# A routed feed-forward moved from a stage of its own to the steps of the two attentions around it

### Which function is being tuned?

```python
x = x + tanh(g_xattn[0]) * masked_causal_attention(ln(x), ctx)      # stage 0
x = x + tanh(g_ffn[0])   * ternary_linear(ln(x))                    # stage 1
x = x + tanh(g_xattn[1]) * attention_one_key_head(ln(x), ctx)       # stage 2
x = x + tanh(g_ffn[1])   * quantised_mlp_with_lora(ln(x))           # stage 3
x = x + tanh(g_xattn[2]) * relative_attention(ln(x), ctx)           # stage 4
x = x + tanh(g_ffn[2])   * routed(ln(x))                            # stage 5, below
x = x + tanh(g_xattn[3]) * attention(ln(x), ctx, mask)              # stage 6, 16 heads
x = x + tanh(g_ffn[3])   * experts(ln(x))                           # stage 7, 32 experts

def routed(x):                                # one sample: 128 x 256
    probs = softmax(x @ gate_w.T)             # 10 choices, 8 true and 2 null
    weights, selected = top_k(probs, 2)
    tw = weights * (selected < 8)
    nw = tw / where(tw.sum(-1) > 0, tw.sum(-1), 1)
    ew = einsum('tk,tke->te', nw, one_hot(selected, 8))
    z = einsum('td,erd->ter', x, lora_A)      # 8 x rank 16 = 128 columns
    moe = einsum('ter,te,eor->to', z, ew, lora_B) * 2.0
    return x @ base_w.T + base_b + moe
```

### Which lines change?

The stage of its own is gone. Its samples are normalised by POOL, which also writes them to a second buffer, and go through new functions `five_*`, one sample per step. The first samples are begun in the last four steps of the relative attention (ticks t = 0 to 3); in step b of the last attention sample b+2 gets its product and is added, sample b+3 is routed and chosen for, and sample b+4 is normalised and transposed. DVE's choice of two (`five_weigh`) stands at the end of the step. The projected logits and low-rank parts are copied out of PSUM by ACT (`five_keep`) before DVE reads them. The tiles that the feed-forward uses lie beside the attention's instead of over them. The five expert loads wait for the first sample of stage 6 instead of the first of stage 5. The diff's core:

```diff
-    HAS_BIAS = [0, 3, 4, 5, 6]
-    BESIDE = 1
+    HAS_BIAS = [0, 3, 4, 6]
+    BESIDE = (1, 5)
...
-            if then in GROUPED and b + 2 >= NB:
+            if (then in GROUPED or st == 4) and b + 2 >= NB:
...
+        FIRST_TICK, DRAIN_TICK = 5, 3
+        FIVE_NORMED, FIVE_STEPS = 3, 4
+
+        def five_stats(dve, m):
+            s = m % 2
+            if not exists(m):
+                return
+            dve.wait_ge(S["x_added"], at(4, m) + 1)
+            dve.bn_stats(t_bn6[:, s, :], xs(m)).then_inc(S["five_stat"], 1)
+            dve.wait_ge(S["five_stat"], 2 * m + 1)
+            wait(dve, S["five_step"], FIVE_STEPS * (m - 2) + FIVE_NORMED)
+            dve.memset(tick[:, 3:4], 0.0)
+            dve.bn_aggr(t_mv[:, s, :], t_bn6[:, s, :]).then_inc(S["five_stat"], 1)
+
+        def five_tokens(pool, m):
+            s = m % 2
+            if not exists(m):
+                return
+            pool.wait_ge(S["five_stat"], 2 * m + 2)
+            pool.tensor_tensor(t_veps[:, s:s + 1], t_mv[:, s, 1:2], eps_t[:, 0:1], ALU.add).then_inc(S["five_step"], 1)
+            pool.wait_ge(S["five_step"], FIVE_STEPS * m + 1)
+            pool.tensor_tensor(t_rstd[:, s:s + 1], t_veps[:, s:s + 1], eps_t[:, 1:2], ALU.pow).then_inc(S["five_step"], 1)
+            pool.wait_ge(S["five_step"], FIVE_STEPS * m + 2)
+            if m < 2:
+                pool.wait_ge(S["tern_turned"], NB)
+            wait(pool, S["five_turned"], m - 1)
+            pool.tensor_scalar(t_xn[:, s, :], xs(m), t_mv[:, s, 0:1], t_rstd[:, s:s + 1], ALU.subtract, ALU.mult)\
+                .then_inc(S["five_step"], 1)
...
+        def five_turn(pe, m, bank, col):
+            if not exists(m):
+                return
+            pe.wait_ge(S["five_step"], FIVE_STEPS * m + FIVE_NORMED)
+            for k in range(KT):
+                last = pe.transpose(ps[:, bank, col + k * P:col + (k + 1) * P], t_xn[:, m % 2, k * P:(k + 1) * P], ident[:, :])
+            last.then_inc(S["five_turned"], 1)
+
+        def five_copy(act, m, bank, col):
+            if not exists(m):
+                return
+            act.wait_ge(S["five_turned"], m + 1)
+            wait(act, S["f2_done"], m - 1)
+            act.copy(f_tokens[:, m % 2, :, :], ps[:, bank, col:col + D].rearrange("p (k n) -> p k n", k=KT))\
+               .then_inc(S["fxT_ready"], 1)
+
+        def five_route(pe, m, bank, col):
+            if not exists(m):
+                return
+            if m == 0:
+                weights_in(pe, 5)
+                pe.wait_ge(S["set_act"], 1)
+            pe.wait_ge(S["fxT_ready"], m + 1)
+            for k in range(KT):
+                last = pe.matmul(ps[:, bank, col:col + G2 + P], f_tokens[:, m % 2, k, :], gateloraT[:, k, :], start=(k == 0),
+                                 stop=(k == KT - 1))
+            last.then_inc(S["route_in"], 1)
+
+        def five_keep(act, m, bank, col):
+            if not exists(m):
+                return
+            act.wait_ge(S["route_in"], m + 1)
+            wait(act, S["zw_ready"], m - 1)
+            act.copy(f_in[:, m % 2, :], ps[:, bank, col:col + G2 + P]).then_inc(S["five_kept"], 1)
+
+        def five_maximum(dve, m):
+            s = m % 2
+            if not exists(m):
+                return
+            dve.wait_ge(S["five_kept"], m + 1)
+            dve.tensor_reduce(f_r[:, s, 0:1], f_in[:, s, 0:G2], AX.X, ALU.max, negate=True).then_inc(S["route_nm"], 1)
+
+        def five_exp(act, m):
+            s = m % 2
+            if not exists(m):
+                return
+            act.wait_ge(S["route_nm"], m + 1)
+            act.activation(f_e[:, s, :], f_in[:, s, 0:G2], ACT.Exp, bias=f_r[:, s, 0:1]).then_inc(S["route_e"], 1)
+
+        def five_weigh(dve, m):
+            s, STEPS = m % 2, 9
+            at_step = [0]
+            if not exists(m):
+                return
+
+            def then(ins):
+                at_step[0] += 1
+                ins.then_inc(S["route_step"], 1)
+                dve.wait_ge(S["route_step"], STEPS * m + at_step[0])
+            dve.wait_ge(S["route_e"], m + 1)
+            dve.memset(tick[:, 1:2], 0.0)
+            then(dve.max(f_top[:, s, :], f_e[:, s, :]))
+            dve.memset(tick[:, 2:3], 0.0)
+            then(dve.max_index(f_ix[:, s, :], f_top[:, s, :], f_e[:, s, :]))
+            then(dve.tensor_copy(f_ixf[:, s, 0:2], f_ix[:, s, 0:2]))
+            for i in range(2):
+                ins = dve.tensor_scalar(f_s[:, s, i, :], iota10[:, :], f_ixf[:, s, i:i + 1], f_top[:, s, i:i + 1],
+                                        ALU.is_equal, ALU.mult)
+            then(ins)
+            then(dve.tensor_tensor(f_w[:, s, :], f_s[:, s, 0, :], f_s[:, s, 1, :], ALU.add))
+            then(dve.tensor_reduce(f_r[:, s, 1:2], f_w[:, s, 0:E2], AX.X, ALU.add))
+            then(dve.scalar_tensor_tensor(f_r[:, s, 2:3], f_r[:, s, 1:2], 0.0, f_r[:, s, 1:2], ALU.is_equal, ALU.add))
+            then(dve.reciprocal(f_r[:, s, 3:4], f_r[:, s, 2:3]))
+            then(dve.tensor_scalar(f_w[:, s, :], f_w[:, s, :], f_r[:, s, 3:4], None, ALU.mult))
+            assert at_step[0] == STEPS
+            wait(dve, S["zT_done"], m - 1)
+            dve.tensor_tensor(fz[:, s, :].rearrange("p (e r) -> p e r", r=R),
+                              f_in[:, s, G2:G2 + P].rearrange("p (e r) -> p e r", r=R),
+                              bc(f_w[:, s, 0:E2], R, 2), ALU.mult).then_inc(S["zw_ready"], 1)
+
+        def five_turn_z(pe, m, bank):
+            if not exists(m):
+                return
+            pe.wait_ge(S["zw_ready"], m + 1)
+            pe.transpose(ps[:, bank, 0:P], fz[:, m % 2, :], ident[:, :]).then_inc(S["zT_done"], 1)
+
+        def five_copy_z(act, m, bank):
+            if not exists(m):
+                return
+            act.wait_ge(S["zT_done"], m + 1)
+            wait(act, S["f2_done"], m - 1)
+            act.copy(fzT[:, m % 2, :], ps[:, bank, 0:P]).then_inc(S["zT_ready"], 1)
+
+        def five_product(pe, m, bank):
+            if not exists(m):
+                return
+            pe.wait_ge(S["zT_ready"], m + 1)
+            for k in range(KT):
+                pe.matmul(ps[:, bank, 0:D], f_tokens[:, m % 2, k, :], baseT[:, k, :], start=(k == 0), stop=False)
+            pe.matmul(ps[:, bank, 0:D], fzT[:, m % 2, :], lora_bT[:, :], start=False, stop=True).then_inc(S["f2_done"], 1)
+
+        def five_add(dve, m, bank, beside):
+            if not exists(m):
+                return
+            dve.wait_ge(S["f2_done"], m + 1)
+            if beside and exists(m + 1):
+
+                dve.wait_ge(S["five_kept"], m + 2)
+            dve.wait_ge(S["five_step"], FIVE_STEPS * (m + 1))
+            dve.scalar_tensor_tensor(xs(m), ps[:, bank, 0:D], gate(5), xs(m), ALU.mult, ALU.add).then_inc(S["five_added"], 1)
...
+                elif a == 3 and m == 0:
+
+                    pe.wait_ge(S["x_added"], at(4, NB - 2))
+                    pe.wait_ge(S["fxT_ready"], DRAIN_TICK)
+                    pe.wait_ge(S["zT_ready"], DRAIN_TICK - 1)
+                elif a == 3:
+                    pe.wait_ge(S["x_added"], at(6, 0))
...
+                elif m < 2:
+                    pe.wait_ge(S["ov_turned"], NB - 1 + m)
+                else:
+                    pe.wait_ge(S["fxT_ready"], shown(m + DRAIN_TICK))
...
+                elif m == 0:
+                    pe.wait_ge(S["five_added"], 1)
+                else:
+                    if m == 1:
+                        pe.wait_ge(S["oT_ready"], N(0))
+                    pe.wait_ge(S["five_added"], shown(m + 2))
+                    pe.wait_ge(S["five_kept"], shown(m + 3))
...
-                    pe.wait_ge(S["x_added"], at(st, 0))
+                    pe.wait_ge(S["p_ready"], 4 * NB)
+                    if pair == 0:
+                        pe.wait_ge(S["five_kept"], DRAIN_TICK)
+                        pe.wait_ge(S["five_added"], DRAIN_TICK - 1)
+                    else:
+                        pe.wait_ge(S["fxT_ready"], DRAIN_TICK + 1)
...
                     score(b, s, 0)
+                if a == 3 and b >= 0:
+                    if b == 0:
+                        pe.wait_ge(S["oT_ready"], N(0))
+                    five_turn_z(pe, b + 2, 7)
...
+                if a == 3 and b >= 0:
+                    if exists(b + 2):
+                        pe.wait_ge(S["v_ready"], N(b) + 1)
+                    five_product(pe, b + 2, 6)
+                    five_route(pe, b + 3, 6, D)
...
+                if a == 3 and exists(b + DRAIN_TICK + 1) and b >= 0:
+                    pe.wait_ge(S["q_ready"], M(b) + 2)
+                    pe.wait_ge(S["k_ready"], N(b) + 2)
+                    five_turn(pe, b + DRAIN_TICK + 1, 5, 0)
...
+                if a == 3 and b >= 0:
+                    five_copy_z(act, b + 2, 7)
+                    five_keep(act, b + 3, 6, D)
...
-                    if a == 3 and b + 1 < 2:
...
+                if a == 3 and b >= 0:
+                    five_exp(act, b + 3)
...
```

(157 more changed lines are left out.)

67 lines of the change are left out of this document (9 added, 58 removed).

### Where does the old version spend its time?

One profiled execution on the slowest core, in us unless ns is written; L12 is line 12 of the kernel. 1 busy time (PEld: TensorE's weight loads), 2 busy tenths in 40 slices (PEclk: granted clock), 3 DMA queues, 4 the chain that ended last, 5 costly groups with the idle time before them and its releaser, 6 DMA issues.

```text
span 773.3 us, 16142 instructions; the slowest of 8 cores (763.4 to 773.3 us)
## 1 busy us (share of the span) xinstructions
PE 633.9 (82%) x6498; PEld 456.2 (59%) x6506; DVE 407.7 (53%) x949; ACT 275.0 (36%) x513; POOL 234.8 (30%) x339
## 2 busy tenths in 40 slices
PE   5999895999977999799998766899966995665565
PEld 4777774777754658777786544688754542222223
DVE  2678883587865112776777387567764141111112
ACT  1354543344552232545544212366542221111110
POOL 1156346406925012334334023010121531111111
PEclk9899998699996999999999889999995797557757
DMA  7970000000020000000000095000004799999981
GB/s 225 278 275 3 1 2 0 1 2 1 2 110 1 0 1 1 1 2 3 3 2 2 3 297 247 1 2 1 2 1 190 242 329 350 353 344 344 342 303 59
DMA packets 12072, 83.64 MB, mean 108 GB/s; under 512 B 3392, under 2 KB 4800, under 8 KB 7360
## 3 DMA queue, kind: packets, MB, share of 16 engines
q1 hardware_dynamic: 8128, 80.65, 30.4%
q0 software_dynamic: 2560, 1.06, 0.6%
q10 hardware_dynamic: 1312, 0.92, 0.5%
HBM read 79.99 MB, written 1.05 MB: 105 GB/s over the span
## 4 chain that ended last, share of the span: by engine, by line
PE 49%; DMA 17%; issue 12%; DVE 11%; ACT 7%; POOL 3%; SPq 0%; another core or an unknown queue 0%; DVEq 0%; POOLq 0%; ACTq 0%
DMA weights_early<-in_experts 9%; DMA expert_slot<-in_experts 6%; PE ps L769 4%; PE ps L721 4%; PE ps L1103 4%; PE ps L1664 4%; PE ps L1675 4%; PE ps L777 3%; PE ps L1131 2%; PE ps L765 2%; ACT wide L1224 2%; DVE nm L961 2%; PE ps L1049 2%; PE ps L816 2%; PE ps L789 2%
## 5 line engine op out<-in xcount | busy, mean ns | idle before, releaser
L303 POOL TENSOR_TENSOR veps<-mv,const 128x1 f32<-128x1 f32 x56 | 12.6, 224 | 232.4 <-DVE mv L298 224.6
L1978 DVE COPY o_part<-ps 128x256 f32<-128x256 f32 x32 | 13.6, 424 | 114.9 <-PE ps L1896 110.7
L961 DVE TENSOR_REDUCE nm<-ps 128x8 f32<-128x1024 f32 x48 | 58.5, 1219 | 26.1 <-PE ps L769 25.7
L1845 POOL DMA_DIRECT2D o_all<-o_part x64 | 32.1, 506 | 121.4 <-DVE o_part L1978 121.4
L769 PEld LDWEIGHTS ps<-kT,qm 32*128 32x128 f32 x768 | 50.0, 198 | 22.1 <-issue 22.1
L966 DVE TENSOR_TENSOR probs<-ps,nm 128x1024 f32<-128x1024 f32 x48 | 58.8, 1224 | 1.7
L769 PE MATMUL ps<-kT,qm 32*128 32x128 f32 x768 | 59.5, 296 | 0.0
L777 PE MATMUL ps<-const,probs 128*128 128x128 f32 x384 | 52.2, 281 | 3.5 <-ACT probs L877 3.4
L877 ACT ACTIVATE probs<-probs 128x1024 f32<-128x1024 f32 x48 | 49.7, 1057 | 14.2 <-DVE probs L966 14.1
L777 PEld LDWEIGHTS ps<-const,probs 128*128 128x128 f32 x384 | 45.0, 145 | 7.3 <-ACT probs L877 5.8
L927 ACT COPY probs<-ps 128x1024 f32<-128x1024 f32 x48 | 47.4, 1030 | 4.5 <-PE ps L777 4.2
(11 more groups left out here) (264 smaller groups left out, 1428.9 us busy)
## 6 DMA issues: line engine op xcount, KB each, us to landing
weights_early<-in_experts SPq DMA_DIRECT2D x12, 2048.0 KB, 26.7
expert_slot<-in_experts SPq DMA_DIRECT2D x8, 2048.0 KB, 41.4
wide<-in_experts SPq DMA_DIRECT2D x3, 2048.0 KB, 33.3
weights_mid<-in_experts SPq DMA_DIRECT2D x3, 2048.0 KB, 36.0
after_slot<-in_experts SPq DMA_DIRECT2D x3, 2048.0 KB, 39.5
groups_slot<-in_experts SPq DMA_DIRECT2D x3, 2048.0 KB, 42.9
weights_early<-in_weights SPq DMA_DIRECT2D x1, 2377.5 KB, 28.3
weights_early<-in_weights SPq DMA_DIRECT2D x1, 2180.0 KB, 17.8
```

The lines of the kernel that those rows point to most:

```text
L961: dve.tensor_reduce(most, scores, AX.X, ALU.max).then_inc(S["max_done"], 1)
L1845: eng.dma_start(o_all[CT * t + e:CT * t + e + 1, :, :], o_part[CT * t:CT * t + NB, i:i + 1, :])\
```

### How long did it take before?

| What | Value |
|---|---|
| time, median of 3 | 772.18 us (771.45 to 772.2) |
| profiled execution: its time, span of the slowest core (core 6) | 775.22 us, 773.3 us |
| spans of all cores | 763.4 to 773.3 us |
| busy in the span: PE, DVE, ACT, POOL | 633.9, 407.7, 275.0, 234.8 us |
| relative attention, 399 to 417 us: PE, DVE, ACT busy | 17.03, 13.60, 9.25 of 18.00 us |
| last attention, one step (508.26 to 519.44 us) | 11.18 us |
| granted TensorE clock, share of full: 444 to 485 us, 508 to 564 us | 0.91, 1.00 |
| rows of DMA, 444 to 485 us | 0.71 busy, 257 GB/s |

### What happened to the run time?

New time over old: 0.9847, so faster.

The kernel takes 761.82 us (median of 20 runs) against 774.98 us for the kernel before in the same sessions; the ratio is 0.9847, 95% interval [0.9831, 0.9863], so about 11.8 us of 772 are gone. The ratio is taken from the runs in which the cores of neither die ran slow together at a lower clock; the two medians are of all 20.

The account below looks back on a forecast made before the run. The separate feed-forward stage was taken as a chain through DVE, both attentions as bound by PE. Saving 36 - 17 - 7 = 12 us gave 760 us, 748 to 772 in 8 of 10 cases, chance 0.88 faster.

Parts of the forecast that it names:

- The stage that goes: Stretch from relative attention's last output projection to last attention's first scores: 43.2 us removed, some 7 still run, about 36 saved.
- The end of the relative attention: Ends of the relative attention take three choices, transpositions and two products, partly into idle time: 7 us more.
- The last attention: Last attention: 14.2 us per step with waits, so 3.0 us more for each of five, 2 for the sixth: 17 us.
- the wait: Step of the last attention: 14.2 us taken with waits, against 13.4 us by PE's work and about 13.5 by DVE's chain.
- such a lock of the in-order queues: Slower side: DVE's choice, ACT's waits, PE's products lock in a ring; steps 17 us, drain 10, giving 781 us; 0.08 slower.
- the first bound: PE's work per step of the last attention: about 2.5 us more on 10.9 busy, 13.4 us needed.
- The second: Last attention's chain of DVE, exponential, transposition, output projection, addition and choice: about 13.5 us per step.
- The sum: Whole kernel: 36 us leaving the path, minus 17 for the last attention, minus 7 for the relative attention: 12 us saved.
- The expert loads: Expert loads of the 41 us window start later but have the whole last attention to land.
- The end moved forward with its start: Tail of the kernel, bound by transfers, moves forward with its start.

### Why was the prediction right?

**The main cause.** The kernel became 1.5% faster (761.8 us, ratio 0.985 [0.983, 0.986]) because a stage that took 43.1 us by itself, in which PE, DVE and ACT waited for each other's part of one sample, became work beside two attentions. In that place 42.1 us went; the end of the relative attention gave back 11.2 and the last attention 20.1, so these stretches are 10.8 us shorter in the mean of the cores. The mean span is 12.0 us shorter: the other 1.2 us lie in stretches that the change does not touch, and other profiles of kernels with the change do not show them. That the stage had been bound by DVE's choice of two is shown by the kernel before with the choice left out: the stretch fell from 43.1 to 30.6 us and the time from 774.7 to 760.7 us (one run).

**The stage that goes: right.** The prediction took 43.2 us out, of which 7 had to be run anyway, so 36 net. The stretch went from 43.1 to 1.0 us. The first sample's transposition and projections of the last attention now run before the relative attention's last two output projections, about 4.5 us on PE (436.06 to 440.60 us of core 2, part of it at the lower clock). Net that is 42.1 - 4.5 = 37.6 us.

**The end of the relative attention: right in sum.** Taken were 7 us beyond that, measured 11.2 - 4.5 = 6.7. The make-up was not foreseen: 3.7 to 5.2 us come with the first of the relative attention's steps that hold feed-forward work, and this one has no choice in it. The distance between two successive samples' relative-value products grew there from 16.1 to 19.8 us on three cores and to 21.3 on five. PE, with its next products ready, stands first before the transposition of the feed-forward's first sample and waits 1.8 to 1.9 us for POOL's normalising; later in the step it waits 1.0 us for ACT's part of the attention's queries. The 1.5 us more on the five cores are the clock: on core 0 it was 0.79 from 392 to 400 us, and two groups of 32 matmuls behind POOL's wait took 2.78 and 4.71 us, against 2.06 and 3.84 on core 2, where it was 1.00.

**The last attention: PE's bound right, the wait too small and the clock left out, 3 us short.** The prediction took 14.2 us for each of five steps and 2 more than before for the sixth, 17 us in all; the seven steps measured grew by 20.1 us in the mean, 20.9 on an undisturbed core. The first two steps took 12.7 and 13.0 us, the next four 16.4, 16.4, 14.8 and 15.9 on core 2. In these four PE stands idle for 1.67 us before the low-rank weights that it has to turn, since DVE's choice ends only then. The prediction named such a lock of the in-order queues as the way to the slower side, with 17 us per step and with DVE's choice, ACT's waits and PE's products in it. The traces bear out a smaller one: DVE's addition, normalised sample and choice take 3.6 us behind PE's output projection, and PE has 1.9 us of work to do meanwhile. DVE's later wait for ACT's copy (2.12 us) does not lengthen the step. At the full clock such a step takes 14.76 us (step 4 of core 2, and the same in the kernel in which a second key projection fills the wait): PE's 13.0 us of work and 1.7 us of wait. In three of the four steps the clock fell behind the wait and added 1.6 us.

The prediction reckoned 13.4 us for PE's work, 13.5 for DVE's chain, and 0.7 for waits on the larger of the two. With the choice left out the steps take 13.0 us, PE busy for 12.9 of them, so the first bound was near. The second was not measured by itself; the 3.1 us that it took for the choice are 2.8 in the new place. The term that was too small is the wait, 0.7 to 0.8 us against 1.7, because DVE's choice and PE's work lie one behind the other for part of the step; and the clock had no term at all.

**The sum: partly luck.** The prediction added up 36 - 17 - 7 = 12 us; the same three terms measured are 37.6 - 20.1 - 6.7 = 10.8. The missing 3.1 us in the last attention were half made up by the stage that went, and the rest of the agreement lies in 1.2 us that belong to none of the three.

**What the choice's place costs.** With the choice left out of the last attention the kernel took 753.6 us (ratio 0.972) and its first seven steps 88.5 us, against 100.4 with it and 79.55 before the change. So of the 20.9 us given back there, PE's own added work costs 9.0 us and the choice 11.9: 7.0 by the wait, 4.9 by the lower clock. With routing and key projection moved ahead of PE's wait and ACT's copies put in the same order, nothing left out, the four steps took 14.07 us each, the seven steps 95.7 us and the kernel 757.0 us (ratio 0.978).

**The chain of small instructions.** The choice takes 2.8 us on DVE for 128 x 10 values (477.73 to 480.54); instructions on a single column, each waiting for the one before, start 0.20 us apart. The Trainium skill, VectorE: DVE Perf Modes, section The DRAIN you can't avoid, says that the flush of the pipeline after each operation is paid with or without a semaphore between the operations; no run here tells the flush apart from the semaphore.

**The expert loads: a slip without effect.** The prediction said that they start later, reading the change of the awaited count as a later stage. As the additions of the moved feed-forward are no longer counted in that semaphore, the new count is the same number, 32, and stands for the same event, the relative attention's last addition: on core 6 the loads were issued at 444.03 us before and at 448.46 us after, in both 0.03 us after that addition. The end moved forward with its start, as predicted: it took 208.2 us before and 206.5 after, and 207.8 to 208.8 in the three other kernels that hold the change.

**What stays open.** Whether the choice would cost less elsewhere in DVE's step was not tried, nor was the wait for POOL in the relative attention taken away. Why the clock fell in some steps and not in others with the same wait is not known.

### What carries over to other kernels?

Before work is moved beside another stage, take the bound of each engine and then look where a long chain of one engine stands ahead of something that another in-order engine waits for: there the two lengths add up instead of the larger one setting the step. In such a step, put on the waiting engine first what doesn't need the chain's result (here the key projection and the next sample's routing, with ACT's copies in the same order, worth 4.7 of 100.4 us). A wait of the other engine that ends before it is needed again costs nothing: DVE's 2.12 us here did not lengthen the step. A wait of TensorE is to be priced with what follows it, since the work behind it may run at half the clock (here 1.6 us on top of 1.7).

### What did the runs show of the hardware?

- The granted clock fell in steps of the last attention in which PE stood idle for 1.67 us (478.93 to 480.60 us of core 2): it was 0.61 and 0.71 in the two windows of 2.5 us from 480.00 on, and eight matmuls took 1.92 us in place of 1.06. The levels are 1.2 and 2.4 GHz, and each such step lost about 1.6 us. In step 2 the expert loads were still running, in step 3 not (DMA share 0.00), and it had the same clock, 0.90, and length. With 0.57 us of idle time there, four steps in a row took 14.76, 14.76, 14.76 and 14.28 us on all eight cores, with no such loss. The Trainium skill, TensorE: Matmul & The Clock Gate, section A second HAM failure mode: psum-queue depth-cycling, describes another kernel, in bf16, whose clock goes up and down because TensorE idles shortly and often between groups of matmuls. This trace agrees in that the clock fell and rose again around short idle times, 16.4 us against 14.8 for steps of equal work; here one idle time of 1.67 us in a step was enough, with fp32 matmuls.
- The fall doesn't follow from one wait alone. With the change, step 4 of core 2 had the same wait (1.66 us) and kept the clock at 1.00, while on core 0 it fell there and not in step 5. In the kernel with PE's order changed and in the one with the second key projection, where the wait was filled, the clock fell in step 1 instead, on five and on six cores. It did so after idle pieces of 0.5 to 0.9 us at the end of step 0, which with the change alone had no such effect. What decides it is open.
- PE's idle time can be cheaper than it looks and dearer: 0.89 us of useless work per step, put into the wait, made three steps 1.6 us shorter each on every core. The kernel as a whole was not faster for it (763.6 us against 761.8).
